# ViT block on one core: squares added and late rotations made on Pool, weight maxima ahead of the rotations, another order in the second half

## The chip, the core and the metric

One core of one Trainium2 chip runs the whole kernel as one program. Times are device microseconds of that core. The engines are TensorE (PE), VectorE (DVE), ScalarE (ACT), Pool (POOL, GpSimd) and SyncE (SP), which here only issues DMAs. Each works through its own queue of instructions in order; semaphores make one wait for another.

## What is computed

A vision transformer block over 16 images, 37 tokens each (36 patches and a class token), 592 tokens of 256 features, all in float32 at the interface:

```python
h = patches @ W_tok                      # 768 -> 256, class token put in front
x = layernorm(h)
q, k, v, u = split(x @ qkvu_w.T + qkvu_b)    # 8 heads of 32
q, k = lrpe(silu(q)), lrpe(silu(k))      # concat(x*cos(theta*n), x*sin(theta*n)): 64 per head
out = ((q @ k.T) * exp(slope * tril)) @ v    # per image and head
out = out * rsqrt(mean(out**2) + 1e-6)
h = h + (u * out) @ out_w.T + out_b
h = h + quant_ffn(layernorm(h))          # 256 -> 1024 -> 256, relu
```

The feed-forward layer quantises its activations to 8 bits with one scale from the maximum over all tokens, and its weights per output row: the scale of a row is its largest absolute value over 127. So the first FFN product waits for the maximum over all 592 tokens of the second layer norm.

## The kernel before, in words

Tokens are cut into five tiles of 128 (the last has 80) where tokens stand in partitions, into two halves of 8 images (HN = 296 tokens) for the projections, and into six groups of 3, 3, 2 images (111, 111, 74 tokens; groups 0 to 2 are half 0) for attention. PSUM has eight banks. The five engine blocks are written out by hand; their order is the schedule. `acc_order` lists, in TensorE's order, each result that goes to an accumulator bank, and `banks` gives its bank; `acc_slot_free` makes TensorE wait until the bank's last result has been read.

TensorE (from L1099): `embed` (L969), `transpose_ln1` (L978), `channel_proj` for q, k, u by half and 128 rows (L987; each six f32 products by `split_product`, L960), `value_proj` by group (L996), `scores` by group (L1007, banks 4 to 7), `mix` by group (L1026, banks 2 and 3), `sum_squares` by tile (L1042, two products of `sq` with a column of ones), `out_proj` by tile (L1051), `transpose_ln2` by tile (L1061), `sum_weights` (L1083), `spread_max` (L1093, one transpose that spreads the maximum), fillers `keep_warm` (L954), and the FFN (L1192, L1210).

ScalarE: `silu` (L531) writes `act_qk`, which both halves share, so a silu of half 1 waits for the rotations of half 0; `gate` (L539) reads u; `squares` by group (L545) writes `sq`; `weights_round` (L549) turns scaled weights into f16; `rms_square` (L570); `ln2_apply` (L575); `xh_out` (L564).

VectorE: `ln1_stats`, `xT_low`, `wq_low`; `weight_max` and `weight_scales` (L706, L713: maxima of w1 or w2 rows, then scale L717 and reciprocal L720); `rotate` (L738): for q or k of a half two products, with cos and with sin, each 128x592, from `act_qk` and the 37-column table `trig` repeated over 8 images; `values` (L747), `mask_scores` (L752), `gated` (L763: mixed times u gives y), `rms_stat` (L769), `residual` (L775), `ln2_stats` (L801), `ln2_max` (L807), then the maximum (L867 to L871) and `act_scale` (L882).

Pool: masks (L385), rstd and shift of the first norm (L388 to L393), `hb` (L404, residual plus output bias, which waits for `rot_done` 4, all rotations of half 0, at L401), `scale_weights` (L407, L412: 8 operations of 128x256 for w1, 2 of 128x1024 for w2), `rms_scale` (L414, a power through `inv_sqrt`, L378), `ln2_scale`, `ln2_moves`, and the dequantisation factors.

SyncE: the inputs, then for each half and each of q and k two transfers `rotT` (L346) that bring the rotated halves of the heads together, then two transposing DMAs of the rounded weights (L350), in this order in one queue. `scores` of a half wait for all four of its transfers.

## Time and profile before

| | |
|---|---|
| runs | 76.01, 77.61, 77.64 us; median 77.61 us |
| profiled execution | 76.01 us, of which the trace's span is 74.2 us |
| busy share of the span | PE 87%, PEld 66%, DVE 72%, ACT 53%, POOL 43% |
| mean granted TensorE clock | 0.99 |

Times of the trace are microseconds from the span's start. "Busy" is the time in which an engine's instructions were under way; PEld is TensorE's loading of weights, beside its products. In a timeline, neighbouring instructions of the same line are merged: "x8" is their number, and the time is from the first one's start to the last one's end. The bracket says how long the engine had sat idle and what ended it.

### The profile page before, as it was taken

How to read it: one execution, taken by the hardware profiler on the slowest of the kernel's cores; microseconds unless marked ns; L12 is line 12 of the kernel's file. 1: busy time of each engine (PE TensorE's matmuls, PEld its weight loads, DVE VectorE, ACT ScalarE, POOL GpSimd, SP SyncE). 2: the span in 40 equal slices, each digit the busy share in tenths (PEclk: the TensorE clock that was granted, in tenths of full speed). 3: DMA queues.
4: the chain of work that ended last, by engine and by line, in shares of the span. 5: the costliest groups of instructions: out<-in, count | busy, mean ns of one | idle time of the engine just before them, and what ended most of it. 6: DMA issues, size and time to landing. Idle time of an engine off the chain costs nothing.

```text
span 74.2 us, 1506 instructions
## 1 busy us (share of the span) xinstructions
PE 64.4 (87%) x533; PEld 48.8 (66%) x533; DVE 53.5 (72%) x131; ACT 39.3 (53%) x75; POOL 31.9 (43%) x72
## 2 busy tenths in 40 slices
PE   3999699999798999999798999999929989689900
PEld 1256588787597999999578796687605643267600
DVE  0064066569773999969995889858989599789560
ACT  3369901859448225616365069525436199979100
POOL 7000299262860069899500496029465300254000
PEclk9999999999999999999999999999999999999995
DMA  0899999999300079929789900770000000000044
GB/s 8 247 401 362 379 335 380 416 417 433 141 9 0 0 147 268 238 50 212 186 217 84 210 0 9 144 139 0 0 0 0 9 0 0 0 0 0 0 163 164
DMA packets 8935, 10.70 MB, mean 144 GB/s; under 512 B 4704, under 2 KB 7520, under 8 KB 8672
## 3 DMA queue, kind: packets, MB, share of 16 engines
q1 hardware_dynamic: 8784, 10.57, 48.4%
q10 hardware_dynamic: 144, 0.04, 0.5%
q8 instruction: 4, 0.07, 0.4%
q14 instruction: 3, 0.02, 0.1%
HBM read 6.53 MB, written 0.61 MB: 96 GB/s over the span
## 4 chain that ended last, share of the span: by engine, by line
PE 44%; DVE 16%; issue 3%; ACT 2%; DVEq 1%; POOL 1%
PE ps L966 17%; DVE hmx L906 7%; PE ps L1021 7%; PE ps L1056 5%; PE ps L1210 5%; PE ps L1037 4%; DVE h L781 2%; PE ps L958 2%; PE ps L1047 1%; PE ps L1066 1%; DVE y L937 1%; POOL rstd L378 1%; DVEq L106 1%; PE ps L1096 1%; ACT xn L517 1%
## 5 line engine op out<-in xcount | busy, mean ns | idle before, releaser
L973 PE MATMUL ps<-fr,xraw 128*128 128x256 f32 (+1 forms) x36 | 8.4, 379 | 0.0
L378 POOL TENSOR_TENSOR rstd<-veps,minus_half 128x1 f32<-128x1 f32 (+2 forms) x9 | 5.5, 612 | 5.5 <-DVE veps L663 4.0
L958 PE MATMUL ps<-filler 128*128 128x512 bf16 x21 | 6.6, 450 | 1.3 <-POOL filler L361 1.3
L743 DVE TENSOR_TENSOR rot<-act_qk,trig 128x592 f32<-128x592 f32 x8 | 5.9, 780 | 1.6 <-ACT act_qk L536 1.6
L973 PEld LDWEIGHTS ps<-fr,xraw 128*128 128x128 f32 (+1 forms) x36 | 6.2, 177 | 1.1
L973 PE MATMUL ps<-fr 128*128 128x256 f32 x24 | 6.1, 398 | 0.8 <-DMA fr<-front 0.8
L626 ACT ACTIVATE rotT<-ps,deq 128x592 f32<-128x592 f32 x8 | 6.0, 854 | 1.5 <-DVE hmx L906 1.5
L973 PEld LDWEIGHTS ps<-fr 128*128 128x128 f32 x24 | 4.5, 197 | 3.0 <-DMA fr<-front 2.5
L655 DVE SCALAR_TENSOR_TENSOR h<-small,ps 128x256 f32<-128x256 f32 (+1 forms) x5 | 2.4, 480 | 5.3 <-PE ps L973 5.3
L906 DVE TENSOR_REDUCE hmx<-ps 128x1 f32<-128x592 f32 x8 | 5.5, 766 | 0.9 <-PE ps L1192 0.9
L378 POOL TENSOR_TENSOR rrms<-rms,minus_half 128x1 f32<-128x1 f32 x5 | 2.7, 550 | 8.0 <-DVE rms L772 4.3
L517 ACT ACTIVATE xn<-h,shift,rstd 128x256 f32<-128x256 f32 (+1 forms) x5 | 3.0, 600 | 5.7 <-POOL shift L392 5.7
L385 POOL TENSOR_SCALAR mask<-decay,small 111x296 f32<-111x296 f32 x3 | 3.0, 1034 | 6.8 <-DMA small<-early 6.8
L758 DVE TENSOR_TENSOR em<-ps,mask 111x888 f32<-111x888 f32 (+1 forms) x6 | 5.8, 972 | 0.3 <-PE ps L1021 0.2
L412 POOL TENSOR_SCALAR w1s<-w1s,winv 128x256 f32<-128x256 f32 x8 | 5.8, 745 | 0.4 <-DVE winv L720 0.4
L1056 PE MATMUL ps<-wo,y 128*128 128x256 f32 (+1 forms) x20 | 5.5, 396 | 0.3 <-ACT u L542 0.3
L966 PE MATMUL ps<-xT_hi,wq_hi 128*128 128x296 f32 x24 | 5.6, 316 | 0.0
L1021 PE MATMUL ps<-rotT 64*111 64x111 f32 (+1 forms) x96 | 5.4, 255 | 0.0
L404 POOL TENSOR_TENSOR hb<-h,rowb 128x256 f32<-128x256 f32 (+1 forms) x5 | 3.5, 739 | 4.3 <-issue 4.3
L1192 PE MATMUL ps<-fr,wq 128*128 128x296 f16 x32 | 5.0, 294 | 0.4 <-ACT rotT L626 0.2
L966 PE MATMUL ps<-xT_hi,wq_lo 128*128 128x296 f32 x24 | 5.2, 300 | 0.0
L966 PE MATMUL ps<-xT_lo,wq_hi 128*128 128x296 f32 x24 | 5.2, 299 | 0.0
(116 smaller groups left out, 147.0 us busy)
## 6 DMA issues: line engine op xcount, KB each, us to landing
rotT<-rot SPq DMA_DIRECT2D x8, 296.0 KB, 4.1
wq<-w_qkvu SPq DMA_DIRECT2D x2, 512.0 KB, 9.6
w1s<-w SPq DMA_DIRECT2D x1, 1024.0 KB, 11.9
w2s<-w SPq DMA_DIRECT2D x1, 1024.0 KB, 13.9
fr<-front SPq DMA_DIRECT2D x1, 768.0 KB, 6.4
xraw<-patches SPq DMA_DIRECT2D x2, 384.0 KB, 7.1
out<-y SPq DMA_DIRECT2D x4, 148.0 KB, 1.9
fr<-front SPq DMA_DIRECT2D x1, 512.0 KB, 4.1
```

The lines of the kernel that those rows point to most:

```text
L378: return nc.gpsimd.tensor_tensor(dst, src, minus_half[0:n, 0:dst.shape[1]], ALU.pow)
L412: nc.gpsimd.tensor_scalar(src, src, winv[:, j:j + 1], MAGIC, ALU.mult, ALU.add).then_inc(wround_done, 1)
L626: nc.scalar.activation(hT[:, ft, :].rearrange("p (a t) -> p a t", a=2), ps[:, b0:b0 + 2, 0:HN], ACT.Relu, bias=deq[:, 3, ft:ft + 1], scale ...
L743: V.tensor_tensor(rot[:, x, cs, :, hf * HN:(hf + 1) * HN].rearrange("p k (b n) -> p k b n", n=N), act_qk[:, x, :, :].rearrange("p k (b n) ...
L758: V.tensor_tensor(em[0:n, s, :, :, 0:n], ps[0:n, B_SCORE + 2 * s:B_SCORE + 2 * s + 2, 0:NA * GN] .rearrange("p c (a n) -> p c a n", a=NA)[ ...
L906: V.tensor_reduce(hmx[:, ft:ft + 1], ps[:, b0:b0 + 2, 0:HN], AX_XY, ALU.max).then_inc(hmax_done, 1)
L958: nc.tensor.matmul(ps[:, bank, :], filler[:, 0:P], filler[:, :], start=True, stop=True)
L966: last = nc.tensor.matmul(out_, l, r, start=n == 0, stop=n == len(terms) - 1)
L973: last = nc.tensor.matmul(ps[0:n, acc_bank("tok", i), 0:D], x_k(i, k), wtok_k(k), start=k == 0, stop=k == KF - 1)
L1021: last = nc.tensor.matmul(ps[0:n, B_SCORE + 2 * (p % 2) + c, a * GN:a * GN + n], rotT[rows, 1, a, group(p)], rotT[rows, 0, a, group(p)], s ...
L1056: last = nc.tensor.matmul(ps[0:tok(i), acc_bank("out", i), 0:D], y[:, k, P * i:P * i + tok(i)], wo[:, k, :], start=k == 0, stop=k == KD - 1)
L1192: last = nc.tensor.matmul(ps[:, FFN1_BANK[ft % 4] + hf, 0:HN], w1T[:, KD * ft + k, :], q1[:, k, hf * HN:(hf + 1) * HN], start=k == 0, stop ...
```

## The change

- VectorE takes the maxima of w1 in two halves, the first with its scales ahead of the first rotation; the maxima of w2 and their scales come right behind those of the second half of w1. There are three pairs of scale operations instead of two.
- Of the four rotations of half 1, Pool makes three (q with cos and sin, k with cos) and VectorE the last. The rotT transfers of half 1 wait for `rot_pool` too.
- Pool's `hb` no longer waits for the rotations of half 0. Its queue behind: four scalings of w1, three rotations, both of w2, then the other four of w1 in between its further work.
- Pool adds the squares of the two feature halves (`add_squares`, by group) into `sq_sum`, and TensorE's `sum_squares` has one product per tile instead of two. All five rms are read by ScalarE (`rms_square`); `rms_stat` on VectorE is gone.
- TensorE: q 0 0 ahead of the transpose of tile 3, k 0 1 ahead of that of tile 4; `out_proj` 0 and 1 with their sums ahead of u 1 1 and scores 3; the sum of tile 2 between the halves of `out_proj` 2, ahead of mix 5; all transposes of the second norm behind `out_proj` 4; five fillers ahead of `spread_max` and four behind, instead of three, three and six.
- ScalarE's and VectorE's orders follow: `weights_round` of the first half of w1 and of the first half of w2 stand ahead of squares 0; `rms_square` of a tile stands ahead of the next squares; `xh_out` behind `ln2_apply` 2.
- Late results get banks from a table (`late_bank`), with the wait for masks or squares that each bank needs.

Its core (moved calls that the list above tells are left out in part):

```diff
-        acc_order += [("v", 1, 2), ("u", 1, 0), ("u", 1, 1), ("ssq", 0), ("out", 0), ("ssq", 1), ("out", 1)]
-        acc_order += [("ln2", 0), ("out", 2), ("ssq", 2)]
-        n_late = len(acc_order)
-        last_bank = {("out", 3): 5, ("ssq", 3): 6, ("ssq", 4): 4, ("out", 4): 7, ("ln2", 1): 1,
-                     ("ln2", 2): 0, ("ln2", 3): 2, ("ln2", 4): 3}
-        acc_order += list(last_bank)
+        late_bank = {("v", 1, 2): 0, ("u", 1, 0): 1, ("ssq", 0): 4, ("out", 0): 0, ("ssq", 1): 5, ("out", 1): 3,
+                     ("u", 1, 1): 1, ("ssq", 2): 0, ("out", 2): 1, ("ssq", 3): 4, ("out", 3): 5,
+                     ("ssq", 4): 6, ("out", 4): 7, ("ln2", 0): 2, ("ln2", 1): 3, ("ln2", 2): 0, ("ln2", 3): 1,
+                     ("ln2", 4): 5}
+        acc_order += list(late_bank)
         def by_act(what):
 
-            return what[0] in ("q", "k", "u", "ln2") or what[0] == "ssq" and what[1] >= 2
-
-        banks = [ACC_BANKS[n % 6] if n < n_early else ACC_BANKS_LATE[n % 2] if n < n_late else last_bank[what]
-                 for n, what in enumerate(acc_order)]
+            return what[0] in ("q", "k", "u", "ln2", "ssq")
+
+        banks = [ACC_BANKS[n % 6] if n < n_early else late_bank[what] for n, what in enumerate(acc_order)]
+
+        score_bank_free = {("ssq", 0): 3, ("ssq", 1): 3, ("ssq", 3): 5, ("out", 3): 5, ("ssq", 4): 6, ("out", 4): 6}
+        mix_bank_free = {("out", 1): 2, ("ln2", 0): GROUPS, ("ln2", 1): GROUPS}
...
-                    sp.wait_ge(rot_done, 4 * hf + 2 * x + 2)
+                    if hf:
+                        sp.wait_ge(rot_pool, x + 2)
+                    if not hf or x:
+                        sp.wait_ge(rot_done, (2 * x + 2, 5)[hf])
...
-            pool.wait_ge(rot_done, 4)
...
+            def scale_weights(a, lo, hi):
+
+                pool.wait_ge(winv_done, (1 if hi <= FT // 2 else 2, 3)[a])
+                for j in range(lo, hi):
+                    src, col = ((w1s, j), (w2s, FT + j))[a]
+                    nc.gpsimd.tensor_scalar(src[:, j, :], src[:, j, :], winv[:, col:col + 1], MAGIC, ALU.mult,
+                                            ALU.add).then_inc(wround_done[a], 1)
+
+            def rotate_late(x, cs):
+
+                pool.wait_ge(trig_done, 2)
+                pool.wait_ge(acc_read_act, read_value("qk"[x], 1, 1))
+                tab = trig[:, cs, :, :].unsqueeze(2).to_broadcast([P, KD, HB, N])
+                nc.gpsimd.tensor_tensor(rot[:, x, cs, :, HN:T].rearrange("p k (b n) -> p k b n", n=N),
+                                        act_qk[:, x, :, :].rearrange("p k (b n) -> p k b n", n=N), tab,
+                                        ALU.mult).then_inc(rot_pool, 1)
+
+            def add_squares(g):
+
+                pool.wait_ge(sq_done, g + 1)
+                nc.gpsimd.tensor_tensor(sq_sum[:, group(g)], sq[:, 0, group(g)], sq[:, 1, group(g)],
+                                        ALU.add).then_inc(sq_added, 1)
...
-            scale_weights(0)
-            rms_scale(0)
-            scale_weights(1)
...
+            scale_weights(0, 0, FT // 2)
+            rotate_late(0, 0)
+            rotate_late(0, 1)
+            rotate_late(1, 0)
+            scale_weights(1, 0, KD)
+            scale_weights(0, FT // 2, FT // 2 + 1)
+            add_squares(0)
+            scale_weights(0, FT // 2 + 1, FT // 2 + 2)
+            add_squares(1)
+            rms_scale(0)
+            add_squares(2)
             rms_scale(1)
+            scale_weights(0, FT // 2 + 2, FT)
             ln2_scale(0, 1)
             ln2_moves(0, 1)
-            rms_scale(2)
             ln2_scale(1, 2)
             ln2_moves(1, 2)
+            add_squares(3)
+            rms_scale(2)
+            add_squares(4)
             rms_scale(3)
+            add_squares(5)
             rms_scale(4)
             ln2_scale(2, 3)
             ln2_moves(2, 3)
...
+            silu(0, 0, 0)
             xT_high(3)
-            silu(0, 0, 0)
+            silu(0, 0, 1)
             ln1_apply(4)
-            silu(0, 0, 1)
             silu(1, 0, 0)
+            silu(1, 0, 1)
             xT_high(4)
-            silu(1, 0, 1)
             gate(0, 0)
             silu(0, 1, 0)
             silu(0, 1, 1)
             gate(0, 1)
             silu(1, 1, 0)
             silu(1, 1, 1)
-            weights_round(0)
+            weights_round(0, 0)
+            weights_round(1, 0)
             squares(0)
             squares(1)
             gate(1, 0)
+            rms_square(0)
             squares(2)
+            rms_square(1)
+            weights_round(1, 1)
             gate(1, 1)
-            weights_round(1)
+            weights_round(0, 1)
             ln2_apply(0)
+            ln2_apply(1)
             squares(3)
+            rms_square(2)
+            squares(4)
+            rms_square(3)
+            squares(5)
+            rms_square(4)
+            ln2_apply(2)
             xh_out(0)
-            squares(4)
-            rms_square(2)
-            squares(5)
-            rms_square(3)
-            rms_square(4)
-            ln2_apply(1)
             xh_out(1)
-            ln2_apply(2)
             xh_out(2)
...
+            weight_max(0, 0, FT // 2)
+            weight_scales(0)
             rotate(0, 0)
             xT_low(4)
             rotate(0, 1)
             dve.wait_ge(row_late_in, 16)
             for p in range(HG):
                 values(0, p)
-            weight_max(0, 0, FT)
-            weight_scales(0)
-            rotate(1, 0)
+            weight_max(0, FT // 2, FT)
+            weight_scales(1)
+            weight_max(1, 0, 1)
+            weight_max(1, 1, KD)
+            weight_scales(2)
             values(1, 0)
             values(1, 1)
-            rotate(1, 1)
+            rotate(1, 1, (1,))
             mask_scores(0)
             mask_scores(1)
             values(1, 2)
             gated(0)
             mask_scores(2)
             gated(1)
-            weight_max(1, 0, 1)
             gated(2)
-            rms_stat(0)
-            weight_max(1, 1, KD)
-            weight_scales(1)
             residual(0)
+            ln2_stats(0)
+            residual(1)
+            ln2_stats(1)
+            ln2_max(0)
             mask_scores(3)
-            rms_stat(1)
-            ln2_stats(0)
             mask_scores(4)
-            residual(1)
             gated(3)
             mask_scores(5)
             gated(4)
-            ln2_stats(1)
-            ln2_max(0)
-            gated(5)
             ln2_max(1)
             residual(2)
+            gated(5)
             ln2_stats(2)
             residual(3)
             ln2_sums(3)
             ln2_max(2)
+            ln2_moments(3)
             residual(4)
             ln2_sums(4)
-            ln2_moments(3)
             ln2_moments(4)
             ln2_eps(3, TT)
             ln2_max(3, 4)
...
-                last.then_inc(acc_filled, 1)
+                pe.wait_ge(sq_added, TILE_GROUP[i] + 1)
+                pe.wait_ge(consts_set, CONSTS)
+                nc.tensor.matmul(ps[:, acc_bank("ssq", i), 0:1], sq_sum[:, P * i:P * (i + 1)], ones[:, :],
+                                 start=True, stop=True).then_inc(acc_filled, 1)
...
+            channel_proj("q", 0, 0)
             transpose_ln1(3)
-            channel_proj("q", 0, 0)
             channel_proj("q", 0, 1)
             channel_proj("k", 0, 0)
+            channel_proj("k", 0, 1)
...
-            channel_proj("u", 1, 1)
             sum_squares(0)
             out_proj(0)
+            sum_squares(1)
+            out_proj(1)
+            channel_proj("u", 1, 1)
             scores(3)
-            sum_squares(1)
             scores(4)
-            out_proj(1)
             mix(3)
             scores(5)
             mix(4)
-            transpose_ln2(0)
-            out_proj(2)
+            out_proj(2, range(0, 1))
+            sum_squares(2)
+            out_proj(2, range(1, KD))
             mix(5)
-            sum_squares(2)
+            sum_squares(3)
             out_proj(3)
-            sum_squares(3)
             sum_squares(4)
             out_proj(4)
-            pe.wait_ge(*acc_read(acc_order.index(("ssq", 4))))
-            keep_warm(6, 3)
+            transpose_ln2(0)
             transpose_ln2(1)
-            keep_warm(6, 3)
+            transpose_ln2(2)
+            pe.wait_ge(acc_read_act, read_value("ssq", 4))
             sum_weights()
-            transpose_ln2(2)
+            pe.wait_ge(acc_read_act, read_value("ssq", 3))
+            keep_warm(WARM_BANK, 5)
             spread_max(0)
             transpose_ln2(3)
             transpose_ln2(4)
-            pe.wait_ge(*acc_read(last_in_bank(1, len(acc_order))))
-            keep_warm(1, 6)
+            keep_warm(WARM_BANK, 4)
```

## Rows read from the trace of the kernel before

**Rows 1.** The page, part 2: granted TensorE clock in 40 slices of the span.
```profile
PEclk9999999999999999999999999999999999999995
```

**Rows 2.** Chain of waits, in order of time: start us, length us, what.
```profile
23.38 9.38 PE ps L966 x72
...
41.75 0.96 PE ps L1021 x16
42.72 0.54 PE ps L1047 x4
...
44.22 1.06 PE ps L1056 x4
...
52.83 0.40 DVE h L781
...
55.46 0.17 DVE gm L871
...
56.64 1.30 PE ps L958 x6
57.93 0.54 PE ps L1192 x4
```

**Rows 3.** Timeline of VectorE: start, us, operation, [idle before <-releaser].
```profile
23.46 1.47 DVE L743 TENSOR_TENSOR rot<-act_qk,trig 128x592 f32<-128x592 f32 x2 [1.56 <-ACT act_qk L536]
...
27.44 2.27 DVE L710 TENSOR_REDUCE wmax<-w1s 128x8 f32<-128x2048 f32 x1
29.75 0.45 DVE L717 TENSOR_SCALAR wscale<-wmax 128x8 f32<-128x8 f32 x1
...
33.14 1.57 DVE L743 TENSOR_TENSOR rot<-act_qk,trig 128x592 f32<-128x592 f32 x2
...
41.72 0.17 DVE L717 TENSOR_SCALAR wscale<-wmax 128x2 f32<-128x2 f32 x1
```

**Rows 4.** Timeline of Pool, the same columns.
```profile
26.67 3.50 POOL L404 TENSOR_TENSOR hb<-h,rowb 128x256 f32<-128x256 f32 x5 [4.33 <-issue]
...
42.19 2.21 POOL L412 TENSOR_SCALAR w2s<-w2s,winv 128x1024 f32<-128x1024 f32 x2 [0.99 <-DVE winv L720]
```

**Rows 5.** Timeline of TensorE, the same columns.
```profile
19.91 0.41 PE L983 MATMUL ps<-small,xn 128*128 128x128 f32 x2 [0.38 <-ACT xn L517]
...
50.78 1.07 PE L1056 MATMUL ps<-wo,y 128*80 128x256 f32 x4
...
55.67 0.32 PE L1096 MATMUL ps<-small,gm 128*128 128x128 f32 x1 [1.49 <-DVE gm L871]
```

**Rows 6.** Line 412 on Pool, from 30 to 32 us, then whole: ns min/median/max.
```profile
L412 POOL TENSOR_SCALAR w1s<-w1s,winv x1: 1507/1507/1507, 30.5 to 30.5; 128x256 f32<-128x256 f32 x1
...
L412 POOL TENSOR_SCALAR w1s<-w1s,winv x8: 472/478/1595, 30.5 to 35.9; 128x256 f32<-128x256 f32 x8
```

**Rows 7.** Groups of Pool by shape: operation xcount | busy us, mean ns.
```profile
L385 POOL TENSOR_SCALAR mask<-decay,small 111x296 f32<-111x296 f32 x3 | 3.0, 1034 | 6.8 <-DMA small<-early 6.8
L404 POOL TENSOR_TENSOR hb<-h,rowb 128x256 f32<-128x256 f32 x4 | 2.8, 742 | 4.3 <-issue 4.3
L378 POOL TENSOR_TENSOR rrms<-rms,minus_half 128x1 f32<-128x1 f32 x5 | 2.7, 550 | 8.0 <-DVE rms L772 4.3 <-ACT rms L572 3.7
...
L397 POOL TENSOR_TENSOR wq_lo<-wq,wq_hi 128x512 fp32r<-128x512 f32 x1 | 1.3, 1265 | 0.0
...
L466 POOL TENSOR_TENSOR bias_q<-small,winv 128x10 f32<-128x10 f32 x1 | 0.2, 205 | 0.0
```

**Rows 8.** Timeline of ScalarE, columns as in rows 3.
```profile
31.38 0.51 ACT L536 ACTIVATE act_qk<-ps,small 128x296 f32<-128x296 f32 x1 [0.31 <-PE ps L966]
...
43.34 1.15 ACT L561 ACTIVATE w2q<-w2s,minus_magic 128x1024 f16<-128x1024 f32 x1 [2.77 <-POOL w2s L412]
...
49.20 0.26 ACT L572 ACTIVATE rms<-ps,rms_eps 128x1 f32<-128x1 f32 x1 [1.17 <-PE ps L1047]
```

**Rows 9.** DMA issues: xcount, KB each, median us to landing.
```profile
rotT<-rot SPq DMA_DIRECT2D x8, 296.0 KB, 4.1
```

More of the change, by code:

```diff
@@ L371, in _ @@
             nc.gpsimd.memset(mv2[:, TT - 1, :], 1.0).then_inc(consts_set, 1)
-            for k in range(KD):
-                nc.gpsimd.memset(sq[:, k, T:TP], 0.0).then_inc(consts_set, 1)
+            nc.gpsimd.memset(sq_sum[:, T:TP], 0.0).then_inc(consts_set, 1)
             for xt in (xT_hi, xT_lo):
@@ L736, in _, with rotate @@
             xT_low(3)
-            def rotate(hf, x):
-                for cs in range(2):
+            def rotate(hf, x, parts=range(2)):
+                for cs in parts:
                     dve.wait_ge(trig_done, 2)
@@ L1032, in mix @@
                     pe.wait_ge(sq_done, p - 1)
+                if p == 3:
+                    pe.wait_ge(acc_read_dve, read_value("out", 1))
                 pe.wait_ge(em_done, p + 1)
```

72 lines of the change are left out of this document (31 added, 41 removed).

## The prediction, made before the change was run

> **What bounds the kernel now.** I read the page first: TensorE has the largest busy share, but that average covers stages with different limits, so the chain of waits came second. From 23.4 to 50 us it runs almost wholly through TensorE: one block of 9.38 us of projections, then scores, mixes and output products. Then it passes to VectorE, residuals (the last at 52.83) and statistics, to the maximum at 55.46, and after six filler matmuls the first FFN product starts at 57.93 [rows 2]. Behind that nothing of the change acts, so I measure it by when that product starts. Third, the timelines of VectorE, Pool and TensorE up to 57.93: who has room, and in what order each queue holds its work. VectorE idles 1.56 us at 21.9 and is packed from 23.46 until it masks the first scores, behind its last rotations (33.14 and 1.57, so 34.7) [rows 3]. Pool waits 4.33 us before hb, which starts only behind VectorE's fourth rotation, and ends the second weight scaling at 44.4 [rows 4]. TensorE waits 1.49 us for the maximum at 55.67 [rows 5].
>
> **Front.** Product q 0 0 goes ahead of the transpose of tile 3. That transpose waited 0.38 us for ScalarE at 19.91 [rows 5], and the product needs only tiles 0 to 2, so it starts behind the embedding, at 19.5 (19.91 less 0.38), instead of behind the transpose. The transpose of tile 4 now stands behind k 0 1. A product of this kind takes 0.82 us and a value product 0.71: seven and five of them fill the block of 9.38 us that starts at 23.38 with k 0 1 [rows 2], so the value products began at about 24.1. Now four products and two transposes of 0.3, from 19.5, end at 23.4: 0.7 us sooner. That is TensorE's gain, if anything uses it.
>
> **VectorE before the masks.** It gains the half maximum in the idle 1.56 us (half of 2.27 is 1.15), and three of its rotations (0.75 each, half of 1.5 [rows 3]) go, 2.25 us. It takes on the maxima of w2 (2 x 1.2) and two more pairs of scale operations (0.35 each). Without any hold: 21.9 + 1.15 + 0.4, four rotations 2.95, xT 0.3, values 1.1, second half maximum 1.15, scales 0.4, w2 2.35, scales 0.4, two values 0.75, last rotation 0.75, which is 33.6. Before it was 34.7.
>
> **What Pool and VectorE do to each other.** A scaling operation of w1 takes Pool 472 ns, but two of the eight took 1507 and 1595 [rows 6]. They began at 30.5 and 33.4, each beside a pair of rotations of VectorE (30.35 and 33.14, rows 3 has the second), and ended just behind it: Pool stood still for the whole pair. The other way, VectorE's w1 scale at 29.75 took 0.45 us instead of 0.17 (the w2 one at 41.72) and ended with the last hb of Pool at 30.17 [rows 3, 4]: 26.67 + 3.50. So I add rotation time and Pool time up instead of letting them overlap. This matters because the change drops hb's wait for the rotations: hb now starts at 22.35, in the middle of them.
>
> **Pool's queue in the changed kernel**, in its order: hb 3.5 [rows 4], four scalings of w1 1.9, stood still for four rotations 2.95, small holds 0.2: from 22.35 that is 30.9. The silus of q and k are done by then: the last of k ended at 31.9 [rows 8] and comes 0.7 sooner, at 31.2, and its rotation is the third; those of q end 2.5 ahead of it, at 28.7. Then three rotations of R each, and once more 0.75 for VectorE's last one. Then w2, 2 x 1.12 [rows 4].
>
> R is not in the trace. Pool's two-input operation takes 742 ns for 256 elements and 1265 for 512 [rows 7], 2.04 ns an element, which gives 1.43 for 592: the low end. The mask operation has rows of 37 elements as the rotation has, and takes 1034 for 296 where the scaling's slope (472 for 256 [rows 6], 1105 for 1024 [rows 4]) gives 0.51: 65 ns more for each of its 8 rows. Sixteen rows would make R 2.47, the high end. I take 1.6, near the low end, since the nearest row is the operation of the same kind, and the mask writes rows 111 apart while the rotation writes and reads one stretch of 296 per k; only its table repeats. Three at 1.6: the rotations end at 30.9 + 4.8 + 0.75 = 36.45.
>
> The Trainium skill (GPSIMD Engine Reference, Performance versus the Vector engine) gives 4497 ns for a two-input add of 2048 elements; in proportion that is an estimate of 1.3 for R, and the sum below would come out 0.4 us under the kernel before instead of 0.5 over; by the mask row it would be 3.1 over. No page speaks of short rows.
>
> **From there to scores 3, step by step.** w2 twice 2.24, scaling 0.48, first addition 0.43 (205 ns at 10 elements and 742 at 256 [rows 7] give 0.43 for 111), scaling 0.48, second addition 0.43: TensorE gets the sum of squares of tile 0 at 36.45 + 4.06. ScalarE rounds w2's first half ahead of the first squares, 1.15 [rows 8], and is done in time (rotations' end + 2.65). Then sum 0.27 (half of 0.54 [rows 2], one product in place of two), ScalarE's rms 0.26 [rows 8], Pool's power 0.55 [rows 7], third addition 0.34, sum of tile 1 0.27, output product 1.06 [rows 2], u 1 1 1.03: 3.78. With 0.3 for some eight hand-overs, scores 3 start 8.1 behind the rotations, at 44.55. (u 1 1 is six products of 0.17, as before.) TensorE alone would be there sooner: from mix 0 it has 6.9 us of work up to scores 3, so with the masks at 33.6 to 36.1 (the late end if a Pool rotation holds VectorE's last one and the w2 scales in full) mix 0 starts a little over 1 us later and scores 3 at 41.6 to 44.1. Pool sets the end, not TensorE. The second rotT transfers (issued from 36.5 on, 4.1 us to landing in the median [rows 9]) and w1's transposing (now issued about 46, needed by the weight sums near 55) are in time, hidden by Pool's chain.
>
> **From scores 3 to the FFN.** Two scores of 0.96 [rows 2], one of 0.69 and two mixes of 0.52 up to mix 4: 3.65, plus 0.1 for a mask. Then half an output product, sum 2, its other half, mix 5, sum 3, out 3, sum 4, out 4: 4.26 of work, plus 0.8, because squares 4 now stand behind the rms of tile 2 on ScalarE, and addition 4 behind Pool's power. VectorE has tiles 2 and 3 done by then, so the last residual starts at once; in the kernel before it started at 52.83 [rows 2], 1.0 behind the product's end at 51.85 [rows 5]. Residual, statistics, rstd, maximum: 2.6. But TensorE has the transpose of tile 2 (its xn late by Pool's order), the weight sums 0.54 and five fillers 1.08 ahead of the spreading, which loses 0.7. Spreading, two transposes, four fillers 0.87 (six were 1.30 [rows 2]): 1.75. Out 4's end to the FFN: 5.1; before it was 6.1. Together 3.75 + 5.06 + 5.1 = 13.9.
>
> The FFN starts at 44.55 + 13.9 = 58.45 against 57.93: +0.5 us. On the profiled execution's own 76.01 (span 74.2) that is 76.5. The median of the runs shown is 77.61, 1.6 above it, so I forecast 78.1. The clock stays at the upper level, 2.4 GHz: granted in full in every slice but the last, the one that holds the idle 1.49 us too [rows 1, 5].
>
> **Rivals.** *A, slower: short rows on Pool.* If the rotation pays for each row of 37 as the mask does, R is 2.47 and its three cost 2.6 us more: rotations end at 39.05, scores 3 at 47.15, the FFN at 61.05, +3.1, or 80.7. It becomes slower by over 2% (1.55 us, about what a measurement of this kernel tells from no change) from R = 1.95 on. For it: the only row with that shape. Against: another kind of operation, with a spread output.
>
> *B, faster: Pool keeps pace.* If hb and the rotations mostly slip past each other, Pool's queue without standing still gets to the rotations by 28.7, and ends them at 33.0 with R = 1.43. Then TensorE and VectorE set the pace: masks at 33.6, mix 0 at 34.7, scores 3 at 41.6, the FFN at 55.5, -2.4 us, or 75.2. For it: the half of the sum-of-squares work that goes, the emptied tail, the 0.7 us at the front. Against: both long rows of 1507 and 1595. The Trainium skill (SBUF — State Buffer, SBUF: two separate sides) calls the shared ports an exclusive lock for a whole instruction, which those two rows bear out; by it B has little room, except where the two queues happen not to meet.
>
> *C: the change does its part but the front gives nothing back*, since the rotations of half 0 come up to 1 us later behind the maximum and the holds, and with them rotT. Scores 0 then start up to 0.5 later, which the masks hide: a part of the forecast, without a time of its own.
>
> **Chances.** Forecast 0.43 (R up to 1.95; own range 77.0 to 79.2), A 0.29, B 0.28. So faster by over 2% 0.28, within 2% 0.43, slower 0.29. The range takes in B nearly whole and A up to R = 2.4: 75.4 to 80.5.
>
> **What would show it.** Pool's rotation at 1.4 to 1.9 us where nothing holds it; hb spread over 22.4 to 29 with operations of 1.5 us or more; Pool the releaser ahead of the first two sums of squares, and a stall of TensorE over 0.5 us behind mix 2; scores 3 at 44 to 45; residual 4 at once behind the last output product; the spreading directly behind five fillers. Wrong if the first addition comes before 38 (then B), or a rotation lasts over 2 us (A).

## The result, and the profile after

The changed kernel takes 79.38 us, the median of twelve runs (78.06 to 81.01), against 76.12 us for the kernel before on the same chips (75.56 to 77.68). The ratio is 1.034, with a 95% interval of 1.029 to 1.039: slower by 2.6 us. Ratios here and below are taken from undisturbed runs, so they differ from the quotients of the medians, which take in all runs (79.38 over 76.12 is 1.043). The profiled execution took 78.72 us (span 76.9) against 76.01 (74.2), so the two traces show the loss in full.

The measure of the prediction was the start of the first FFN product. To take out that the inputs came 0.34 us later in this execution, I count from the last six embedding products of tile 4 (18.07 us in the trace before, 18.41 after), both by TensorE's timeline, where the FFN starts at 57.77 before (57.93 in the chain [rows 2], which lets the fillers end first) and at 60.48 now. From the one to the other it was 39.70 us and is 42.07. Until mix 0, the first mixing product, it was 17.74 (mix 0 at 35.81) and is 19.90 (38.31). So 2.2 of the 2.4 us are lost ahead of mix 0, and mix 0 to FFN takes 22.17 us against 21.96: the second half of the change gives nothing and costs little. The lines of the trace before that this rests on, with VectorE's second pair of rotations (start us, us, engine, line, operation, out<-in, count, idle before):

```profile
18.07 1.46 PE L973 MATMUL ps<-fr,xraw 128*80 128x256 f32 x6
...
32.69 1.81 PE L1021 MATMUL ps<-rotT 64*111 64x111 f32 x32
...
35.81 0.59 PE L1037 MATMUL ps<-em,v 111*32 111x111 f32 x16 [0.39 <-issue]
...
57.77 2.26 PE L1192 MATMUL ps<-fr,wq 128*128 128x296 f16 x16
```
```profile
25.08 1.45 DVE L743 TENSOR_TENSOR rot<-act_qk,trig 128x592 f32<-128x592 f32 x2
```

The chain of waits, in the stretch that was one block of TensorE in the kernel before [rows 2] (start us, us, what):

```profile
23.72 3.05 PE ps L995 x24
...
26.80 1.05 DVE rot L779
27.85 0.25 DVE xT_lo L684
...
28.14 5.91 PE ps L995 x42
34.05 1.60 issue
35.66 1.81 PE ps L1052 x32
```

Two breaks are new: TensorE stands for 1.4 us until VectorE has made the low part of tile 4, and for 1.6 us ahead of scores 0, whose releaser the chain doesn't name. The scores take the rotated values through the rotT transfers. From the end of VectorE's fourth rotation to scores 0 it was 6.16 us before (26.53 to 32.69) and is 6.15 now (29.51 to 35.66); in the traces of the runs below it is 5.8 to 6.2. So behind the second break lies VectorE again, in its timeline:

```profile
22.16 1.21 DVE L746 TENSOR_REDUCE wmax<-w1s 128x4 f32<-128x1024 f32 x1
23.40 2.06 DVE L753 TENSOR_SCALAR wscale<-wmax 128x4 f32<-128x4 f32 x1
25.50 0.18 DVE L756 RECIPROCAL winv<-wscale 128x4 f32<-128x4 f32 x1
25.59 2.26 DVE L779 TENSOR_TENSOR rot<-act_qk,trig 128x592 f32<-128x592 f32 x2
27.78 0.31 DVE L684 TENSOR_TENSOR xT_lo<-ps,xT_hi 128x160 fp32r<-128x160 f32 x1
28.01 1.50 DVE L779 TENSOR_TENSOR rot<-act_qk,trig 128x592 f32<-128x592 f32 x2
...
31.66 0.47 DVE L753 TENSOR_SCALAR wscale<-wmax 128x4 f32<-128x4 f32 x1
...
34.61 0.17 DVE L753 TENSOR_SCALAR wscale<-wmax 128x2 f32<-128x2 f32 x1
...
35.54 1.27 DVE L779 TENSOR_TENSOR rot<-act_qk,trig 128x592 f32<-128x592 f32 x1
36.74 2.06 DVE L794 TENSOR_TENSOR em<-ps,mask 111x888 f32<-111x888 f32 x2
```

An operation on four numbers a partition took 2.06 us; its like took 0.17 in the trace before with Pool idle [rows 3], and so did the one at 34.61, which met only the last 0.12 us of Pool's rotations. The rotation pair behind it took 2.26 where the next pair took 1.50. Pool's timeline of the same stretch says what ran beside them:

```profile
22.64 3.50 POOL L409 TENSOR_TENSOR hb<-h,rowb 128x256 f32<-128x256 f32 x5
26.11 4.11 POOL L417 TENSOR_SCALAR w1s<-w1s,winv 128x256 f32<-128x256 f32 x4
30.75 3.99 POOL L425 TENSOR_TENSOR rot<-act_qk,trig 128x592 f32<-128x592 f32 x3 [0.52 <-ACT act_qk L569]
35.08 2.73 POOL L417 TENSOR_SCALAR w2s<-w2s,winv 128x1024 f32<-128x1024 f32 x2 [0.34 <-DVE winv L756]
...
39.90 0.42 POOL L432 TENSOR_TENSOR sq_sum<-sq 128x111 f32<-128x111 f32 x1 [1.65 <-ACT sq L580]
```

Hb's five operations ran back to back and at full pace (725 to 735 ns each). The small operation of VectorE stood through the second, third and fourth of them and came through ahead of the fifth, which followed without a gap. The scalings of w1 took 4.11 us for 1.9 us of work beside the rotation pairs; the rotations, 3.99 us for three, ended at 34.74. Pool then idled 1.65 us for ScalarE's squares, which follow mix 0.

TensorE's timeline, all its waits over 0.3 us between 27 and 61 us but for two, and the lines that the prediction named:

```profile
18.41 1.46 PE L1002 MATMUL ps<-fr,xraw 128*80 128x256 f32 x6
...
28.14 0.54 PE L995 MATMUL ps<-xT_hi,wq_hi 128*128 128x296 f32 x2 [1.38 <-DVE xT_lo L684]
...
35.66 1.81 PE L1052 MATMUL ps<-rotT 64*111 64x111 f32 x32 [1.60 <-issue]
...
38.31 0.59 PE L1070 MATMUL ps<-em,v 111*32 111x111 f32 x16
...
43.69 0.35 PE L1080 MATMUL ps<-ones,sq_sum 128*128 128x1 f32 x2 [0.51 <-POOL sq_sum L432]
...
45.76 1.81 PE L1052 MATMUL ps<-rotT 64*111 64x111 f32 x32
48.18 0.59 PE L1070 MATMUL ps<-em,v 111*32 111x111 f32 x16 [0.61 <-DVE em L794]
...
52.28 0.35 PE L1080 MATMUL ps<-ones,sq_sum 128*128 128x1 f32 x2 [0.63 <-POOL sq_sum L432]
...
57.05 0.41 PE L1098 MATMUL ps<-small,xn 128*128 128x128 f32 x2 [1.21 <-ACT xn L610]
...
57.70 1.24 PE L987 MATMUL ps<-filler 128*128 128x512 bf16 x5
58.78 0.27 PE L1128 MATMUL ps<-small,gm 128*128 128x128 f32 x1
...
60.48 1.75 PE L1224 MATMUL ps<-fr,wq 128*128 128x296 f16 x12 [0.20 <-DVE fr L925]
```

The small waits behind mix 0 (those shown, 0.34 at 41.85 and 0.50 at 54.12) and the 1.21 for the third transpose eat what the halved squares work and the emptied tail give; the spreading of the maximum at 58.78 follows directly on the fillers and the FFN starts at 60.48.

### The profile page after: what moved, and what is told of

Read it like the earlier page. It is cut to its first block, busy times and chain, and to the rows that moved or that the text cites. A ratio compares the mean times of both kernels' runs of the same rounds, so it can differ in the third digit from the quotient of the medians.

```text
span 76.9 us, 1496 instructions
## 1 busy us (share of the span) xinstructions
PE 63.3 (82%) x520; PEld 47.9 (62%) x520; DVE 54.9 (71%) x129; ACT 39.3 (51%) x77; POOL 38.8 (50%) x80
## 4 chain that ended last, share of the span: by engine, by line
PE 56%; DVE 15%; DMA 9%; issue 6%; POOL 5%; ACT 3%; SPq 1%; DVEq 1%
PE ps L995 19%; PE ps L1002 14%; DMA fr<-front 9%; DVE hmx L935 7%; PE ps L1052 5%; PE ps L1242 5%; POOL rrms L384 3%; PE ps L1070 3%; PE ps L1088 2%; PE ps L1080 2%; PE ps L1012 2%; PE ps L987 1%; DVE em L794 1%; ACT rms L604 1%; DVE rot L779 1%
## 5 line engine op out<-in xcount | busy, mean ns | idle before, releaser
L1002 PE MATMUL ps<-fr 128*128 128x256 f32 x24 | 6.8, 438 | 0.5 <-DMA fr<-front 0.5
L987 PE MATMUL ps<-filler 128*128 128x512 bf16 x18 | 5.8, 462 | 1.3 <-POOL filler L368 1.3
L1002 PEld LDWEIGHTS ps<-fr 128*128 128x128 f32 x24 | 5.2, 224 | 2.6 <-DMA fr<-front 1.8
L1052 PEld LDWEIGHTS ps<-rotT 64*111 64x111 f32 (+1 forms) x96 | 4.5, 163 | 2.3 <-issue 2.1
L569 ACT ACTIVATE act_qk<-ps,small 128x296 f32<-128x296 f32 x8 | 3.9, 503 | 3.9 <-PE ps L995 3.9
```

Source lines behind the costliest of these rows:

```text
L569: nc.scalar.activation(act_qk[:, x, m, :], ps[:, acc_bank("qk"[x], hf, m), 0:HN], ACT.Silu, bias=vec[:, col:col + 1]).then_inc(acc_read_ac ...
L987: nc.tensor.matmul(ps[:, bank, :], filler[:, 0:P], filler[:, :], start=True, stop=True)
L1002: last = nc.tensor.matmul(ps[0:n, acc_bank("tok", i), 0:D], x_k(i, k), wtok_k(k), start=k == 0, stop=k == KF - 1)
L1052: last = nc.tensor.matmul(ps[0:n, B_SCORE + 2 * (p % 2) + c, a * GN:a * GN + n], rotT[rows, 1, a, group(p)], rotT[rows, 0, a, group(p)], s ...
```

## The experiments

**Theory H (hold):** hb now runs back to back in the middle of VectorE's first rotations; the two engines hold each other, and the rotations and tile 4's low part come late. **Rivals:** M, the half maximum and its scales are simply in the way, with or without Pool; P, the prediction's own chain on Pool (rotations, w2, additions) sets the end; O, the order of rms, squares and additions behind mix 0.

### Put the wait back (e1), take the maximum away (e2), both (e3), another form of the scales (e4)

e1, ahead of hb in Pool's queue:

```diff
+            pool.wait_ge(rot_done, 4)
```

> The changed kernel with one line put back: Pool's hb waits for the four rotations of half 0. Theory 1 (hb, set free, holds VectorE's scale operation and first rotations, and through them xT of tile 4 and the rotT transfers): the w1 scale takes 0.2 us instead of 2.06, the first rotation starts at 23.6 and no pair of half 0 lasts over 1.5, TensorE's 1.38 us stall ahead of q 1 0 goes, scores 0 start at 33.0 to 33.5 instead of 35.66, and the time falls 1.5 to 2.5 us below the changed kernel's 79.4 (ratio to before 1.00 to 1.015), though Pool's queue runs some 3 us later. Rival 2 (the maximum put ahead of the first rotation delays it by itself): scores 0 stay behind 35, under 0.5 us gained. Rival 3 (the new round trips TensorE, ScalarE, Pool in the second half cost the time): scores 0 come sooner but the FFN starts less than 0.5 us sooner.

Measured: 81.59 us, ratio 1.062 (1.050 to 1.074), where 1.00 to 1.015 was expected. The front did as H says: the first scale operation took 0.17 and both rotation pairs 1.45, and scores 0 began at 32.39. Yet the kernel is slower than the changed one. VectorE's timeline shows why:

```profile
31.15 4.61 DVE L754 TENSOR_SCALAR wscale<-wmax 128x2 f32<-128x2 f32 x1
...
35.88 0.74 DVE L786 TENSOR_TENSOR v<-ps,rowb 128x256 f32<-128x256 f32 x2
```

and Pool's, beside it:

```profile
29.98 1.86 POOL L418 TENSOR_SCALAR w1s<-w1s,winv 128x256 f32<-128x256 f32 x4
31.80 3.94 POOL L426 TENSOR_TENSOR rot<-act_qk,trig 128x592 f32<-128x592 f32 x3
```

The delay of hb moved Pool's next series under the next small operation of VectorE, and the hold grew from 2.06 to 4.61 us: it ended with the series. The values behind it came late, TensorE did next to nothing for 4.7 us, and then ran at its lower clock. From the windows view (us, then busy us and count of PE, PEld, DVE, ACT and POOL, granted clock, DMA share, GB/s), of the profiled execution, 82.61 us:

```profile
34.20:38.90 4.70, 0.98 (x7) 0.80 (x7) 4.67 (x7) 1.24 (x2) 4.37 (x5) 0.95 0.54 129
38.90:47.50 8.60, 8.60 (x79) 6.79 (x80) 3.56 (x8) 2.06 (x7) 2.56 (x7) 0.50 0.30 72
```

So the hold is real, and it doesn't belong to hb: a series of scalings and rotations held the same small operation too.

e2, in VectorE's queue:

```diff
-            weight_max(0, 0, FT // 2)
-            weight_scales(0)
             rotate(0, 0)
...
                 values(0, p)
+            weight_max(0, 0, FT // 2)
+            weight_scales(0)
```

> The changed kernel with the first half maximum of w1 and its scales moved behind the rotations of half 0 and the values; hb stays free. Theory 1: VectorE's rotations now meet hb themselves. A rotation waited 0.7 us for one hb operation, so the first pair starts near 23.5 and ends at 25.5 to 26.2 instead of 27.85, the second by 27.8 instead of 29.5; 1 to 1.7 us gained, ratio 1.01 to 1.02. If a rotation can be held over several hb operations as the scale was, the first pair ends only at 27.5 and nothing is gained. Rival 2: the whole loss of the front goes (2.5 us, ratio 1.00).

Measured: 79.82 us, 1.054 (1.041 to 1.068). The size is less sure than the interval says: the profiled run took 78.12 us at a granted clock of 1.00, where five runs of the kernel before beside it at 1.00 have a mean of 75.71 (1.032), and the other three took 79.42 to 80.73 at 0.95 to 0.98. The first rotation pair took 4.30 us instead of 1.5: its second rotation stood through four of hb's five operations (hb ran from 22.11 to 26.13), so rival M falls: without the maximum the hold sits on the rotations. The scales, now at 31.13 and 33.99, took 0.39 and 0.57 beside the scalings and Pool's rotations (31.91 to 35.85). Those two, under the same kind of series as in e1, were let through at the end of the operation in progress.

e3 is e1 and e2 together.

> Both: hb waits for the rotations, and the maximum and scales stand behind them. Theory 1: as the kernel with the hb wait alone to within 0.4 us, since the maximum fits VectorE's idle time ahead of the first rotation. Rival 2: 1 us or more faster than with the hb wait alone.

Measured: 85.16 us, 1.106 (1.093 to 1.118), the slowest of all and 3.6 us above e1, which it was expected to match within 0.4. The second scale operation began at 30.64 and took 5.73 us, through all four scalings of w1 and all three rotations of Pool (30.60 to 36.34), and the maxima of w2 still stood between it and the values; TensorE waited 4.59 us for these and ran at its lower clock behind that (granted 0.50 from 42 to 50 us).

e4, in the scales, with hb as in the changed kernel:

```diff
-                V.tensor_scalar(wscale[:, cut], wmax[:, cut], Q_EPS, 1.0 / 127.0, ALU.max, ALU.mult)\
-                    .then_inc(wscale_done, 1)
+                for c in range(cut.start, cut.stop):
+                    last = V.tensor_scalar(wscale[:, c:c + 1], wmax[:, c:c + 1], Q_EPS, 1.0 / 127.0, ALU.max, ALU.mult)
+                last.then_inc(wscale_done, 1)
```

> The changed kernel with each w1 and w2 scale operation of 128x4 or 128x2 written as operations of one column, 128x1; hb stays free. The hold of 2.06 us belongs to the wide form if theory 1's reading is right (one-column operations of the kernel before ran beside Pool at 0.15 us): four columns take 0.3 to 0.6 us in all, the first rotation starts at 24.0 to 24.3 and is held up to 0.7, scores 0 start 1 to 1.5 us sooner, ratio 1.015 to 1.025. Rival: any operation of VectorE waits while Pool's operations follow each other without a gap; then the columns wait 2 us too and the time stays at 1.034.

Measured: 78.81 us, 1.027 (1.015 to 1.039). VectorE's timeline:

```profile
22.41 0.34 DVE L754 TENSOR_SCALAR wscale<-wmax 128x1 f32<-128x1 f32 x4
...
22.87 3.62 DVE L780 TENSOR_TENSOR rot<-act_qk,trig 128x592 f32<-128x592 f32 x2
```

Four columns went through in 0.34 us in the middle of hb (21.64 to 25.71), so a form of one element a partition isn't held. The rotation pair behind them then was, for 2.1 us. The hold moves to the next operation that can be held. The maximum itself, 1.2 us in every trace, never was, and neither were the masks and the values, which read a bank of PSUM: a mask of 111x888 took 1.07 to 1.08 us and a value operation 0.40 to 0.43 in every trace, beside Pool's rotations (e5) too.

### Hb's wait alone (b1), nothing meets (e5), the order behind mix 0 (e6), all together (n1)

b1 is the kernel before without its `pool.wait_ge(rot_done, 4)`.

> The kernel before with only hb's wait for the rotations of half 0 dropped. Theory 1: hb runs from 22.3 in a series of five and holds VectorE's first rotation from 23.46 to about 25, so the pair of rotations lasts 3 to 3.6 us instead of 1.47, scores 0 start 1.5 to 2 us later than 32.7, and the kernel becomes slower: ratio 1.015 to 1.03. Rival (hb alone does no harm; it is the maxima and the moved rotations): ratio 0.995 to 1.005.

Measured: 77.91 us, 1.013 (1.002 to 1.024). The first rotation pair took 3.48 us (1.47 before [rows 3]), and scores 0 began at 34.38 behind a wait of 1.65, against 32.69 before. By itself, with nothing else of the change, the dropped wait costs about 1 us (1.6 up to the FFN in the trace); that is a part of the loss and not all of it.

e5 restores hb's wait, uses the columns and gives Pool the fourth late rotation too, so that no operation of VectorE that can be held runs beside a series of Pool.

```diff
+            pool.wait_ge(rot_done, 4)
...
             rotate_late(1, 0)
+            rotate_late(1, 1)
...
-            rotate(1, 1, (1,))
```

> The changed kernel with the hb wait put back, the scale operations in one-column form, and the fourth late rotation on Pool too, so that none of VectorE's two-input or wide scale operations stands beside a series of Pool's. Theory 1, as the last runs changed it (the loss is VectorE held until a gap in Pool's back-to-back series, wherever the two meet): no hold at all, scores 0 at 32 to 33, mix 0 near 34.4 instead of 38.3, no stall of TensorE over 1 us before mix 2. Pool's own queue then sets the second half: hb to 30.0, w1 to 31.9, four rotations of 1.32 to 37.1, and scores 3 some 8 us behind, near 45; ratio 1.005 to 1.025 to before, 4 to 5 us less than with the hb wait alone. Rival (the wait alone made TensorE idle, clock and all, through some other path such as the later rotT transfers): stalls of 2 us ahead of v 1 2 or mix 0 stay and the ratio stays above 1.045.

Measured: 79.86 us, 1.046 (1.033 to 1.058), not the 1.005 to 1.025 that was expected. Nothing was held and mix 0 began at 35.18, 3.1 us sooner than in the changed kernel. Then rival P came true. Pool's and TensorE's timelines:

```profile
26.71 3.52 POOL L410 TENSOR_TENSOR hb<-h,rowb 128x256 f32<-128x256 f32 x5 [4.38 <-issue]
30.21 1.84 POOL L418 TENSOR_SCALAR w1s<-w1s,winv 128x256 f32<-128x256 f32 x4
32.02 5.25 POOL L426 TENSOR_TENSOR rot<-act_qk,trig 128x592 f32<-128x592 f32 x4
37.26 2.20 POOL L418 TENSOR_SCALAR w2s<-w2s,winv 128x1024 f32<-128x1024 f32 x2
```
```profile
39.94 0.46 PE L1072 MATMUL ps<-em,v 74*32 74x74 f32 x16 [1.95 <-ACT sq L582]
41.48 0.56 PE L1082 MATMUL ps<-ones,sq_sum 128*128 128x1 f32 x2 [1.08 <-POOL sq_sum L433]
```

Hb at 26.7 pushes the rotations to 37.3, w2 behind them, ScalarE rounds w2 ahead of its squares, and TensorE waits 1.95 and 1.08 us. Its clock was the lower one from 41.5 to 48 us (granted 0.50), after 0.57 us of work in 3.6; the expectation had no term for that. P is the second bound, hidden in the changed kernel by the holds.

e6 is the changed kernel with the other order behind mix 0: on ScalarE and Pool the squares and additions of the next group stand ahead of the rms and power of the tile before.

```diff
             add_squares(3)
-            rms_scale(2)
             add_squares(4)
-            rms_scale(3)
+            rms_scale(2)
             add_squares(5)
-            rms_scale(4)
+            rms_scale(3)
             ln2_scale(2, 3)
             ln2_moves(2, 3)
+            rms_scale(4)
```

> The changed kernel with, on ScalarE, the squares of a group ahead of the rms of the tile before, on Pool its addition ahead of that tile's power, and the rstd of tile 2 ahead of the power of tile 4. The changed kernel's TensorE waits 0.51, 0.63 and 0.50 us for sums of squares and 1.21 for xn of tile 2. If these round trips are a real part of the loss, 1.2 to 2 us go: ratio 1.01 to 1.02 instead of 1.034. Rival (another wait ends last there, VectorE's residuals): TensorE's waits shrink but the maximum of the second norm comes less than 0.4 us sooner.

Measured: 78.73 us, 1.020 (1.007 to 1.033), the changed kernel at 1.034 on the other chips. In the profile the third transpose waits 0.18 in place of 1.21, the hold stays at 2.07, and tile 4 to FFN is 41.18 in place of 42.07. So O is worth about 0.9 us; its intervals and the changed kernel's (1.029 to 1.039) overlap, and n5 puts it at 0.5 to 0.6.

n1 is e5 and e6 together, with hb taken out of Pool's front: tile 0 ahead of the fifth scaling of w1, tile 1 behind the second addition, tiles 2 to 4 behind the second LayerNorm's first two tiles.

```diff
-            for i in range(TT):
+            def add_bias(i):
...
             scale_weights(1, 0, KD)
+            add_bias(0)
             scale_weights(0, FT // 2, FT // 2 + 1)
```

> Both of these together, and hb moved in Pool's queue into its idle stretches behind the rotations (tile 0 ahead of the fifth scaling of w1, tile 1 behind the second addition, tiles 2 to 4 behind the second norm's shift of tile 1), with the first scaling still behind VectorE's rotations of half 0. By theory 1: Pool's four rotations end at 33.7 to 34.2 instead of 37, nothing is held, scores 3 start near 42, the first FFN product near 56: 1.5 to 2.5 us below the kernel before, ratio 0.97 to 0.985. If Pool's queue or the round trips still set the pace: 0.99 to 1.01.

Measured: 74.51 us (74.47 to 74.57), 0.978 (0.972 to 0.985): faster than both. Pool's timeline:

```profile
26.12 1.86 POOL L418 TENSOR_SCALAR w1s<-w1s,winv 128x256 f32<-128x256 f32 x4 [4.39 <-DVE rot L786]
28.17 5.27 POOL L426 TENSOR_TENSOR rot<-act_qk,trig 128x592 f32<-128x592 f32 x4 [0.19 <-ACT act_qk L575]
33.43 2.22 POOL L418 TENSOR_SCALAR w2s<-w2s,winv 128x1024 f32<-128x1024 f32 x2
35.62 0.72 POOL L410 TENSOR_TENSOR hb<-h,rowb 128x256 f32<-128x256 f32 x1
```

Nothing of Pool runs while VectorE rotates, four rotations end at 33.4, and mix 0 starts at 34.58. Tile 4 to FFN is 38.53.

### What n1 needs, and what it doesn't (n2 to n5, each n1 with one edit)

n2 makes the scales one wide operation again (the removed line of e4's diff).

> The fastest kernel so far (0.978) with the scale operations back in the changed kernel's wide form, 128x4 and 128x2. The w2 one then stands at 30.9 us, beside Pool's four rotations (28.2 to 33.4). Theory 1 (the wide form waits for a gap in Pool's series, a column does not): it lasts until 33.4, 2.5 us instead of 0.2, or at least until Pool's next operation ends, up to 1.3; with the long hold v 1 2 and mix 0 come 1 to 2 us later: ratio 0.99 to 1.01. Rival (the form does not matter, only the order of Pool's queue did): 0.975 to 0.985 and the operation takes 0.2 us.

Measured: 74.41 us, 0.978 (0.967 to 0.988), as n1. VectorE's timeline, and Pool's beside it:

```profile
30.40 0.26 DVE L759 TENSOR_SCALAR wscale<-wmax 128x2 f32<-128x2 f32 x1
```
```profile
27.97 5.28 POOL L426 TENSOR_TENSOR rot<-act_qk,trig 128x592 f32<-128x592 f32 x4 [0.36 <-ACT act_qk L575]
```

I had expected a long hold here, as in e1: the same operation, beside Pool's rotations again. It came through in 0.26 us, at the end of the rotation in progress. A miss, and it leaves open when a hold ends at once and when it doesn't.

n3 gives the fourth late rotation back to VectorE.

> The fastest kernel so far with the fourth late rotation back on VectorE, as in the changed kernel. It stands at 32.0 us there; Pool's three rotations end at 32.15, and its scaling of w2 follows without a gap. Theory 1: if VectorE gets in between, 0.9 us and hidden by scores 0, and Pool is 0.5 to 1.3 us ahead: ratio 0.965 to 0.98. If it is held over the w2 series, until 34.4, mix 0 comes 1.5 us later: 0.99 to 1.00. Rival (two-input operations do not wait for Pool): always the first.

Measured: 74.80 us, 0.983 (0.969 to 0.997); by its interval no different from n1. VectorE's rotation ran at 32.21 for 0.85 us, and Pool's w2 pair beside it took 2.75 in place of 2.22.

n4 computes the sums of squares as the kernel before does, two products a tile on TensorE and no addition on Pool (the products' part):

```diff
-                nc.tensor.matmul(ps[:, acc_bank("ssq", i), 0:1], sq_sum[:, P * i:P * (i + 1)], ones[:, :],
-                                 start=True, stop=True).then_inc(acc_filled, 1)
+                for k in range(KD):
+                    last = nc.tensor.matmul(ps[:, acc_bank("ssq", i), 0:1], sq[:, k, P * i:P * (i + 1)], ones[:, :],
+                                            start=k == 0, stop=k == KD - 1)
+                last.then_inc(acc_filled, 1)
```

> The fastest kernel so far with the sums of squares as before, two products per tile on TensorE and no additions on Pool. TensorE gets 5 x 0.27 us more work, Pool loses six operations of 0.33 to 0.42, and the way from squares to rms is 0.6 us shorter for each tile. If the additions are worth what they take off TensorE: 1 us slower, ratio near 0.99. If the way through Pool costs as much as it saves (TensorE waits 0.51 and 0.65 us for sums there): within 0.4 us of it, 0.973 to 0.983.

Measured: 73.79 us (73.66 to 74.11), 0.970 (0.960 to 0.980), the fastest of all; no run of it is as slow as the fastest of n2 (74.13), on the same chip. TensorE's waits for Pool's additions are gone. Taking the sums off TensorE costs about 0.5 us: 0.6 against n2 (74.41 less 73.79; n2 stands in for n1, which ran on another chip and took as long), 0.4 in the traces up to the FFN (38.53 in n1, 38.11). It came a little below both forecasts (0.973 to 0.983, or 0.99).

n5 puts the changed kernel's order of rms and squares back.

> The fastest kernel so far with the changed kernel's order of rms and squares on ScalarE and Pool. On the changed kernel that order alone made 1.4% (1.034 against 1.020). If the two effects add up: 0.99 to 0.995, and TensorE waits again over 1 us for xn of tile 2. If another wait hides it in the faster kernel: 0.98 to 0.985.

Measured: 75.02 us (74.97 to 75.06), 0.986 (0.976 to 0.995). The third transpose waits 1.20 again, where n1 has 0.18; the loss against n1 and n2 is 0.5 to 0.6 us in the medians and 0.9 in the traces up to the FFN.

### All of them side by side

Mix 0 is its start in TensorE's timeline, the last column the time from tile 4's last embedding products to the FFN, as above (39.70 before, 42.07 changed). Both are from the profiled execution, whose time stands beside the median; those of e1, e3 and e5 lie 0.9 to 1.8 us above it.

| kernel | median us | profiled us | ratio | mix 0 | tile 4 to FFN |
|---|---|---|---|---|---|
| b1 | 77.91 | 77.21 | 1.013 | 37.03 | 41.30 |
| e1 | 81.59 | 82.61 | 1.062 | 38.90 | 46.37 |
| e2 | 79.82 | 78.12 | 1.054 | 37.58 | 42.59 |
| e3 | 85.16 | 86.99 | 1.106 | 42.15 | 50.58 |
| e4 | 78.81 | 77.44 | 1.027 | 36.81 | 41.56 |
| e5 | 79.86 | 80.80 | 1.046 | 35.18 | 44.51 |
| e6 | 78.73 | 78.03 | 1.020 | 38.26 | 41.18 |
| n1 | 74.51 | 74.51 | 0.978 | 34.58 | 38.53 |
| n2 | 74.41 | 74.36 | 0.978 | 34.26 | 38.57 |
| n3 | 74.80 | 74.95 | 0.983 | 34.95 | 38.47 |
| n4 | 73.79 | 73.66 | 0.970 | 34.25 | 38.11 |
| n5 | 75.02 | 75.05 | 0.986 | 34.65 | 39.46 |

e1, e3 and e5 hold long stretches at the lower clock. The n kernels ran at a mean granted clock of 0.99 to 1.00 in all their 20 runs, the kernel before at 0.97 to 0.98 in four of seven beside n1 and in five of seven beside the others. Against its two runs at 1.00 on n4's chip (75.66 and 75.95 us) n4's 73.79 is 0.973. All five n kernels have the clean front (mix 0 at 34.3 to 35.0) and a free chain behind it; e5 has only the first, e6 only a part of the second.

## Why the prediction was right and wrong

The time, 78.1 against 79.38, lay in the range (75.4 to 80.5), but the effect didn't come as forecast: +0.5 us was the sum, +2.4 (39.70 to 42.07) to +2.6 (the ratio) was measured. The forecast stood on 77.61, a median of three, of which 1.6 us was no part of the sum; all twelve runs of the kernel before, these three among them, have 76.12. From there the sum would have given 76.6. The base was 1.5 us too high and the effect too small by over 2, so the nearness of 78.1 is in part luck. Slower by over 2% had a chance of 0.29, all of it for a slow rotation on Pool, which didn't come.

**Right.** *Front*: q 0 0 at 19.52 (19.5 forecast) and the value products at 23.58 (23.4). *Hb* from 22.64 (22.35). *That Pool's scalings and VectorE's rotations add up*: the scalings stood still for the rotations, as from the two long rows [rows 6], and Pool was through with them at 30.22, waited 0.52 us for the silu, and began its first late rotation at 30.75 against 30.9. The Trainium skill (SBUF — State Buffer, SBUF: two separate sides) calls the port pair an exclusive lock that one instruction holds "for the whole instruction"; two scalings of w1 agree (1115 and 982 ns, with a wait for one rotation each), while the third waited for two rotations in a row (1590 ns), as the long ones before had, and VectorE's scale for three operations of hb. *Additions*: 0.42 and 0.34 (0.43 and 0.34). *Tail*: residual 4 came at once, at 55.49, behind its product (which ended at 55.41), the spreading directly behind five fillers, and from the last output product to the FFN it was 5.07 us (5.1). The maximum stood ready at 58.37, 3.0 us behind the product (2.6), so the fillers cost 0.4 us (58.78), not 0.7. *Clock*: the upper level throughout.

**Wrong, and the step that failed: VectorE's sum up to the masks, added up "without any hold" (0.4 for the first scales, 1.47 for a rotation pair), so that mix 0 would start "a little over 1 us later".** I let VectorE and Pool add up for the rotations and the scalings, where Pool is the one that waits, and let VectorE lose nothing to hb: my sign for it, hb spread to 29 us with operations of 1.5 us or more, failed, since hb ran at full pace and VectorE stood. The trace before had one row of it, 0.45 us in place of 0.17 [rows 3], and I read that as the size of a hold, where it was only what was left of one Pool operation. Measured, from start to start: the first scales 2.19 us (23.40 to 25.59) for 0.4, the first rotation pair 2.19 for 1.47, the second scales 0.60 for 0.4, and the last rotation 1.27 for 0.75. Together that is 1.8 + 0.7 + 0.2 + 0.5 = 3.2, and VectorE's last rotation ended at 36.8 for 33.6. Mix 0 came 2.5 us later than before (38.31 against 35.81). I also had the late end of that step (masks at 36.1) written down and dismissed, since Pool's chain was to be later still; the masks came at 36.74, behind even that. b1 and e4 show the same hold on the rotations, e1 and e3 on the scales.

**Rival C named the place, but not the size.** Its rotations of half 0, "up to 1 us later", ended 3.0 us later (29.51 against 26.53 in the trace before; 0.34 of it is the later input), and the masks didn't hide it: scores 0 came 3.0 us later (35.66 against 32.69), mix 0 2.5.

**Pool's queue.** R is 1.33 us (three in 3.99) for 1.6: under my low bound of 1.43, which read the slope between 256 and 512 elements of two different operations. Rows of 37 show no cost here, so rival A's mechanism is refuted. The estimate of 1.3 from the Trainium skill's figure (GPSIMD Engine Reference, Performance versus the Vector engine) was the nearest. The rotations ended at 34.74 for 36.45, w2 at 37.81 for about 38.7. So "Pool sets the end, not TensorE" was wrong in this kernel: Pool idled 1.65 us ahead of the first addition, which waits for squares behind the late mix 0. The second addition, the one that the sum of tile 0 waits for, ended at 41.59 for 40.51. That this is only 1.1 us off is an accident of two chains with like ends, and scores 3 at 45.76 for 44.55 follow from the one on VectorE. e5 shows that the Pool chain is real where the front is clean.

**From scores 3 to the FFN**: 14.7 us for 13.9, 0.4 of it up to mix 4, mostly the mask of group 3 (wait 0.61 for 0.1), 0.4 up to the end of the last output product, nothing in the tail. With scores 3 at 45.76 for 44.55, the terms give the 2.0 us by which the FFN (60.48 for 58.45) was late.

**Rival B** asked for queues that happen not to meet. It didn't occur, but n1 built it, with hb moved and the other order behind mix 0 besides: masks at 33.00 (33.6) and mix 0 at 34.58 (34.7). It gains 1.7 us by its ratio where B had 2.4; that 74.51 us lie below B's 75.2 is again the base.

What stays open: why an operation of VectorE stood through several of Pool's in seven kernels (the scales in the changed kernel, e6, e1 and e3; the rotation pair in b1, e2 and e4) and was let through at the end of one in many other places (five at scales, 0.26 to 0.57 us; the last rotation of the changed kernel, e1, e2, e3, e4 and e6, 0.4 to 0.5 late). Over hb the long holds ended ahead of the fifth operation in all five kernels, the one on 80 partitions; over scalings and rotations (e1, e3) only where Pool's series did. No run told the cases apart. Nor is the loss of 2.6 us split completely: hb's wait alone costs 1.0 to 1.6 (b1, by the ratio and by the trace), the order behind mix 0 0.5 to 0.9 (n5, e6), the held form of the first scales about 0.5 (e4, the intervals of 1.027 and 1.034 overlap), and these weren't run one on top of the other.

## What to carry to other kernels

Before a wait is dropped that keeps a Pool series away from VectorE, list every operation of VectorE that will then run beside it and that has two inputs in SBUF or is a wide one from SBUF, even of two to four elements, and price each at anything from one of Pool's operations to the rest of the series; where they must meet, one-column forms passed here, and so did reductions and operations with an input in PSUM. A removed hold moves to the next operation that can be held, so place the whole series where VectorE has none (n1), rather than shift it by one wait (e1). Work taken off the busiest engine is a gain only if what replaces it doesn't stand in a chain of hand-overs: the two products a tile (0.50 to 0.61 us in n4's timeline against 0.28 to 0.35 for one) were cheaper than one product and an addition on Pool.

## What was not expected of the hardware

- A VectorE operation of 128x4 or 128x2 elements, 0.17 us alone, was held over several consecutive operations of Pool: 2.06 us over hb, 4.61 and 5.73 us up to the end of a series of scalings and rotations. A lock held for one instruction doesn't by itself say why the next one of Pool got ahead of the waiting one; in n2 it didn't.
- One column at a time (128x1) was never held: four in 0.34 us in the middle of hb (e4). A reciprocal of 128x4 right behind them took its usual 0.18 us there, and masks and values, with an input in PSUM, took no longer beside Pool's rotations.
- Pool's two-input operation with a table repeated in rows of 37 took 1.33 us for 592 elements, 2.25 ns an element, against 2.9 (742 ns for 256) for hb.
- TensorE's granted clock fell to the lower level (0.50, 1.2 GHz) after 0.98 us of work in 4.7 (e1) and after 0.57 in 3.6 (e5), and stayed there for 8.6 and 6.5 us in which the engine was fully busy. Waits of 1.38 and 1.60 us with full work between them (5.86 us in 5.90, the changed kernel) left it at the upper one.
